# Layer 0's first weight chunk goes first, and TensorE reads its stationaries strided

### What does this kernel compute?

```python
# layer 0: a weight with a low-rank adapter, then a top-1 mixture of 8 experts of rank 16
base  = einsum('bsi,oi->bso', x, L0_cond_weight) + bias
h0    = base + 0.5 * einsum('bsr,or->bso', einsum('bsi,bir->bsr', x, lora_A[itok4]), lora_B)
logit = h0 @ route_w.T;  gate = one_hot(argmax(logit)) * max(logit)
x     = x + einsum('bser,eor->bso', gate[..., None] * einsum('bsd,erd->bser', h0, A), Bw)
# layer 1: the same frame, with W, adapters of rank 16, a base weight W_base + b_base and top-2 of softmax
x     = x + layer1(x)
```

### What was edited?

Layer 0's chunk 0 is issued ahead of layer 1's chunk 0, and its four products are the first after the zeros, of which there are 7 instead of 8. Chunks 1 to 3 of layer 0 keep their place. The copies into `w0_packed`, the tile and their two semaphores are gone: all sixteen stationaries are views of the landed chunk with a step of four elements (16 bytes), and TensorE waits on the transfer itself.

```diff
-        w0_packed = sb("w0_packed", [P, KC, KC, P])
...
-        WARM = 8
+        WARM = 7
...
+            def load_w0_cat0(k):
+                sp.dma_start(w0_cat0_n[:, k, :], w0_cat0[:, k, :]).then_inc(w0_cat0_in[k], 16)
+
+            load_w0_cat0(0)
             load_cat1_w1(0)
             sp.dma_start(labels_n[0:1, :, :], labels.rearrange("(a l) b -> a l b", a=1)).then_inc(labels_in, 16)
             for k in range(1, KC):
                 load_cat1_w1(k)
-            for k in range(KC):
-                sp.dma_start(w0_cat0_n[:, k, :], w0_cat0[:, k, :]).then_inc(w0_cat0_in[k], 16)
+            for k in range(1, KC):
+                load_w0_cat0(k)
...
                 side0 = w0_cat0_n[:, k, D:D + SIDE]
-                pe.wait_ge(w0_low_packed, k + 1)
+                left0 = w0_cat0_n[:, k, 0:D].rearrange("p (d c) -> p c d", c=KC)
+                pe.wait_ge(w0_cat0_in[k], 16)
                 for c in range(KC):
-                    if c == KC // 2:
-                        pe.wait_ge(w0_high_packed, k + 1)
...
-                    last = pe.matmul(bank[:, at:at + SIDE], w0_packed[:, k, c, :], side0,
+                    last = pe.matmul(bank[:, at:at + SIDE], left0[:, c, :], side0,
...
+            multiply_w0(0)
             for k in range(KC):
                 multiply_first_w1(k)
-            for k in range(KC):
+            for k in range(1, KC):
                 multiply_w0(k)
...
-            def pack_w0(k):        # ScalarE: blocks 0 and 1 of chunk k
-                act.wait_ge(w0_cat0_in[k], 16)
-                copy(w0_packed[:, k, 0:KC // 2, :], ...)
...
-            def pack_w0(k):        # VectorE: blocks 2 and 3 of chunk k
-                dve.wait_ge(w0_cat0_in[k], 16)
-                dve.tensor_copy(w0_packed[:, k, KC // 2:KC, :], ...)
```

More of the change, by code:

```diff
@@ L158, in adaln_ffn_kernel @@
         x_loaded = [sem(f"x_loaded_{i}") for i in range(2)]
-        w0_low_packed, w0_high_packed = (sem(n) for n in ("w0_low_packed", "w0_high_packed"))
         w0_cat0_in = [sem(f"w0_cat0_in_{k}") for k in range(KC)]
@@ L815, in high_first @@
                 copy(cat1_w1_s[HIGH][:, k, a:b], cat1_w1_n[:, k, a:b]).then_inc(cat1_w1_high, 1)
-            def pack_w0(k):
-                act.wait_ge(w0_cat0_in[k], 16)
-                copy(w0_packed[:, k, 0:KC // 2, :],
-                     w0_cat0_n[:, k, 0:D].rearrange("p (d c) -> p c d", c=KC)[:, 0:KC // 2, :]).then_inc(w0_low_packed, 1)
             for k in range(KC):
@@ L825, in _ @@
             copy(cat1_w1_s[HIGH][:, 0:KC:2, NB:NCAT], cat1_w1_n[:, 0:KC:2, NB:NCAT]).then_inc(cat1_w1_high, 1)
-            for k in range(KC):
-                pack_w0(k)
             act.wait_ge(w1_rest_in, 16)
@@ L1110, in sum_y @@
                                   b_base_all[:, :].rearrange("p (a b) -> p a b", a=2), ALU.add).then_inc(y_ready, 1)
-            def pack_w0(k):
-                dve.wait_ge(w0_cat0_in[k], 16)
-                dve.tensor_copy(w0_packed[:, k, KC // 2:KC, :],
-                                w0_cat0_n[:, k, 0:D].rearrange("p (d c) -> p c d", c=KC)[:, KC // 2:KC, :]
-                                ).then_inc(w0_high_packed, 1)
             def copy_last_y():
@@ L1125, in _ @@
                 low_w1(2 * k + 1, k, 0, NB)
-            pack_w0(0)
             low_w1(BASES_AT, slice(0, KC, 2), NB, NCAT)
-            for k in range(1, KC):
-                pack_w0(k)
             dve.wait_ge(const_step, 6)
```

### What did one profiled run look like?

How to read it: one execution, slowest core, us unless ns; L and a number is a source line. 1 busy time by engine, 2 the same in 40 slices (tenths; PEclk the granted TensorE clock), 3 DMA queues, 4 the chain that set the end, 5 groups by cost and what they waited for, 6 DMA issues and landing times.

```text
span 87.4 us, 1725 instructions
## 1 busy us (share of the span) xinstructions
PE 83.9 (96%) x580; PEld 82.8 (95%) x580; DVE 53.0 (61%) x207; ACT 35.0 (40%) x100; POOL 23.8 (27%) x52
## 2 busy tenths in 40 slices
PE   6999999999999999999999999999999999999970
PEld 6989999999999999999999999999999999999960
DVE  0064889465657963248499377559549479618730
ACT  5083886928235721331243140407131316024340
POOL 7999012898850022504000200400110200000000
PEclk9999999999999999999999999999999999999999
DMA  3899999971450099900007503030003003000333
GB/s 26 344 286 376 405 398 379 283 244 48 126 140 1 4 317 214 168 14 0 0 0 143 218 8 120 4 120 0 0 0 128 0 4 120 0 0 0 120 120 120
DMA packets 7031, 10.92 MB, mean 125 GB/s; under 512 B 744, under 2 KB 4328, under 8 KB 7022
## 3 DMA queue, kind: packets, MB, share of 16 engines
q1 hardware_dynamic: 6878, 10.68, 38.9%
q10 hardware_dynamic: 144, 0.13, 0.4%
HBM read 7.70 MB, written 2.10 MB: 112 GB/s over the span
## 4 chain that ended last, share of the span: by engine, by line
PE 96%; DVE 0%; issue 0%
PE acc L408 48%; PE layer L511 10%; PE layer L408 7%; PE acc L467 5%; PE bank_x_u L626 4%; PE acc L486 4%; PE bank_x_u L408 3%; PE layer L441 3%; PE acc L578 2%; PE layer L611 1%; PE layer L396 1%; PE bank_x_u L450 1%; PE bank_gated L441 1%; PE bank_gated L396 1%; PE acc L584 1%; PE acc L477 1%
## 5 line engine op out<-in xcount | busy, mean ns | idle before, releaser
L408 PE MATMUL acc<-m_b,x_t 128*128 128x408 f32 x84 | 17.7, 354 | 0.0
L408 PEld LDWEIGHTS acc<-m_b,x_t 128*128 128x128 f32 x84 | 15.1, 188 | 0.0
L408 PE MATMUL acc<-m_a,x_t 128*128 128x256 f32 x84 | 12.1, 284 | 0.0
L408 PEld LDWEIGHTS acc<-m_a,x_t 128*128 128x128 f32 x84 | 11.1, 189 | 0.1
L906 DVE TENSOR_TENSOR cat_w_s<-cat_w_n,cat_w_s 128x512 fp32r<-128x512 f32 (+2 forms) x11 | 6.3, 595 | 6.6 <-ACT cat_w_s L753 6.6
L511 PE MATMUL layer<-m,x_t 128*128 128x168 f32 x64 | 10.3, 306 | 0.0
L342 POOL CAST m_b<-lora_g 128x64 fp32r<-128x64 f32 x8 | 2.2, 271 | 28.9 <-PE acc L408 28.9
L511 PEld LDWEIGHTS layer<-m,x_t 128*128 128x128 f32 x64 | 9.4, 190 | 0.1
L753 ACT ACTIVATE x_t<-x_f 128x512 fp32r<-128x512 f32 x8 | 5.1, 632 | 8.4 <-DVE x_f L996 8.2
L408 PE MATMUL acc<-cat_w_s 128*128 128x392 f32 (+1 forms) x48 | 8.2, 316 | 0.0
L753 ACT ACTIVATE cat_w_s<-cat_w_n 128x512 fp32r<-128x512 f32 (+2 forms) x11 | 5.5, 547 | 5.0 <-DMA cat_w_n<-in_cat_w_dram 5.0
(11 more groups left out here) (123 smaller groups left out, 165.5 us busy)
## 6 DMA issues: line engine op xcount, KB each, us to landing
x_t<-in_x_turned_dram SPq DMA_DIRECT2D x4, 512.0 KB, 4.4
cat_w_n<-in_cat_w_dram SPq DMA_DIRECT2D x4, 452.0 KB, 4.9
out_dram<-y SPq DMA_DIRECT2D x7, 256.0 KB, 2.0
w_cat_n<-in_w_cat_dram SPq DMA_DIRECT2D x4, 340.5 KB, 7.6
g_stack<-g SPq DMA_DIRECT2D x3, 196.0 KB, 4.5
cat_w_n<-in_cat_w_dram SPq DMA_DIRECT2D x1, 512.0 KB, 9.0
lora_a_g<-in_lora_a_dram SPq DMA_DIRECT2D x8, 64.0 KB, 2.0
exp_b_n<-in_exp_b_dram SPq DMA_DIRECT2D x1, 512.0 KB, 7.9
```

What stands on the lines that cost most here:

```text
L408: last = pe.matmul(dst, left[a], right[b], start=start and n == 0, stop=stop and n == 2, skip_group_check=True)
```

### How fast was the old version?

| what | value |
|---|---|
| median of 3 runs | 88.69 us (88.67 to 88.91) |
| the profiled execution: its own time, its span | 89.14 us, 87.4 us |
| TensorE products busy; weight loads busy | 83.9 us (96%); 82.8 us (95%) |
| VectorE, ScalarE, GpSimd busy | 53.0, 35.0, 23.8 us |
| share of the chain that ended last | TensorE 96% |
| layer 1's chunks, KB of one transfer; layer 0's chunks | 452.0; 340.5 |
| issue to landing, layer 1's chunks, shortest, median, longest | 3.5, 4.9, 6.6 us |
| issue to landing, layer 0's chunks | 7.0, 7.6, 8.3 us |

### What did the forecast say?

TensorE was taken to bound the kernel, without a gap from 0.78 us on. One zeros product less, 0.22 us, minus 0.03 us for a small gap, gave about 0.2 us gain: 88.48 us, range 88.15 to 89.60.

### Did it help?

Run time went up by 3.8%.

The changed kernel takes 92.59 us (median of 4, 92.07 to 93.13) against 88.80 us of the kernel before in the same comparison: a ratio of 1.0375, 95% interval 1.0314 to 1.0436. It is slower. The profiled execution took 92.07 us, its span is 90.3 us; it is the fastest of the four, and the profiled execution of the kernel before (89.14 us) lies above its median, so the traces show 2.9 us of loss where the medians show 3.8.

The account below looks back on a forecast made before the run.

Parts of the forecast that it names:

- The sum: TensorE's line: one zeros product less gains 0.22 us, minus 0.03 us for a small gap, about 0.2 us faster; 88.48 us.
- The way to slower: Layer 0's strided weight loads outlast the 115 ns between records: 24 loads, some 50 ns each, 1.2 us; slower by over 0.3%: 0.32.
- Layer 1's chunks come 0.9 to 1.1 us later, and TensorE reaches them later too, so no new wait: Layer 1's transfers: chunks land some 0.9 to 1.1 us later, TensorE reaches them 0.9 to 1.4 us later, no new wait.
- One product of zeros less is worth about 0.2 us: TensorE's start: 0.44 us of useful work moved into the slow stretch is worth 0.22 us later, doubling unchanged.
- The moment at which TensorE's rate doubles: TensorE's start: rate doubles near 5.1 us, after a busy stretch since 0.78 us; expected at the same moment after the change.
- The dropped copies bring nothing: Layer 0's copies, 2.5 us of ScalarE and 1.5 us of VectorE, were hidden, so dropping them brings nothing.
- The first chunk was in time: Layer 0's chunk 0 lands near 3.95 us, 0.28 us earlier than the first chunk before; seven zeros end near 3.89.

### Why was the prediction wrong?

The kernel takes 3.75% more, and the main cause is the step: TensorE's loads of layer 0's stationaries (the operand that it takes in before a product) take longer than the products beside them when each of the 128 float32 lies 16 bytes from the next. A load's record grew from 189 to 330 ns, the distance between records at the fast rate (that after the doubling, which comes a few microseconds into the kernel) from 0.116 to 0.234 us. With the step put into the kernel before in place of the copies, and nothing else, the kernel was slower by 4.1% (interval 3.5 to 4.7%); with the step taken out of the changed kernel, 1.1% was left. With a step of 8 bytes in its place the changed kernel lost 1.1% too, as with no step, and a load's record was 198 ns.

- **The sum, with one gain of about 0.2 us on TensorE and no cost: the step that failed.** It put the stepped loads at nothing, which took for granted that they stay hidden beneath their products. They don't: 24 records at the fast rate, 0.118 us each, make 2.8 us.
- **The way to slower: right mechanism, wrong size.** It named loads that outlast the 115 ns of a record, at some 50 ns for each of 24 loads, 1.2 us. The excess is 118 ns. It came from an assumed 0.4 ns for each column. The one price at hand with a packed row beside it, ScalarE's stepped read (662 against 417 ns for 256 elements, about 1 ns for each), would have given some 120 ns for 128 columns; TensorE's load record grew by 141 ns, 1.1 ns for each column. The row with nearly the right price was quoted and then not used.
- **Layer 1's chunks come 0.9 to 1.1 us later, and TensorE reaches them later too, so no new wait: wrong.** Chunk 0 did come 0.7 us later, but chunk 1 landed at 7.1 us in the trace of the changed kernel and at 8.2 us in that with the step taken out, instead of 5.4 us; in all five traces with the new order it lies between the two. Without the step TensorE stood 1.7 us for it, and the kernel was 1.1% slower; with chunk 1's first products fed from chunk 0 instead (so with another output), it was 0.6% faster than the kernel before. In the profiled execution of the changed kernel only 0.25 us of the wait is left: its chunk 1 came 1.2 us earlier than in the trace without the step, and layer 0's chunk 0 kept TensorE busy 0.75 us longer.
- **One product of zeros less is worth about 0.2 us: right in sign.** The first real product began 0.43 us earlier. With neither step nor wait the new order gained 0.6% (0.1 to 1.1%), about 0.5 us: it agrees with the forecast, but the interval is too wide to give the size. The moment at which TensorE's rate doubles was misread: the two exact products behind the zeros take 0.68 us from start to start at the fast rate (5.84 to 6.52 us in the changed kernel) and not the 0.87 that the prediction worked out, so the 1.34 us that they took in the kernel before put the doubling near 5.7 us by estimate, and not near 5.1. What one product of zeros is worth doesn't hang on that.
- **The dropped copies bring nothing: right.** The old order without copies and without a step ran at 0.9992 (0.9952 to 1.0031) of the kernel before.
- **The first chunk was in time: right.** Forecast near 3.95 us, and TensorE's first product of it started at 3.90, with no gap behind the zeros.

### What carries over to other kernels?

A copy that lies off the critical path may be there to make a load cheap on an engine that is on it: before it is removed, compare the load with the product beside it, and take the price of a stepped read, as an estimate, from a row that has one. Here a step of 8 bytes instead of 16 was enough to keep the loads hidden (198 ns against 330). A layout made before the launch, with a block's columns side by side, needs neither copy nor step, though without the copies the kernel before got no faster. Moving a transfer to the front moved the others back, and not by its own size: look at when each of the next ones lands, and at what the critical engine has to do until then.

### What had not been expected of the hardware

- **The third large transfer lands late, whichever it is.** ScalarE's waits put 1.1 us between the first two of layer 1's chunks and 2.5 us between the second and the third in the kernel before (1.7 and 1.9 us in the trace of that order without copies, where the second was late too). In the changed kernel, with layer 0's chunk in front, the gap of 2.1 us lies between layer 1's chunks 0 and 1, which are now the second and the third transfer; with the step taken out it was 3.3 us. Over all eight traces the gap between the second and the third is 1.9 to 3.3 us. It isn't for want of bandwidth. In the changed kernel without the step, stretch by stretch (length, busy time of the engines, granted clock, share of the DMA engines, GB/s):

```profile
0.00:4.00 4.00, 3.22 (x15) 3.25 (x16) 0.00 (x0) 1.28 (x1) 3.42 (x15) 1.00 0.56 176
4.00:5.00 1.00, 1.00 (x9) 1.00 (x9) 0.00 (x0) 0.10 (x1) 0.94 (x3) 1.00 1.00 275
5.00:6.00 1.00, 1.00 (x8) 0.87 (x7) 0.65 (x2) 0.74 (x2) 1.00 (x1) 1.00 0.97 358
6.00:7.00 1.00, 1.00 (x7) 0.86 (x5) 0.34 (x1) 0.00 (x0) 1.00 (x1) 1.00 1.03 383
7.00:8.00 1.00, 0.19 (x2) 0.00 (x0) 0.00 (x0) 0.00 (x0) 1.00 (x1) 1.00 0.96 377
```

  By 8.0 us some 2.1 MB had been moved (the last column times the length of each stretch, summed), while the first three transfers together hold under 1.3 MB: so data of later transfers had been moved before the third was reported as landed. Why it is the third stays open.

- **The moment at which TensorE's rate doubles is not fixed.** Two kernels with the same start (seven zeros from 0.78 us on, then four packed products) took 1.19 us for those four products in one execution and 1.53 us in the other; at the slow rate, 1.2 GHz, they would take 1.89 us (8 records of 0.236 us, an estimate from the zeros), at 2.4 GHz 0.93. Split between the two rates, that is 0.5 us of slow work in the one and 1.2 us in the other: the doubling came some 0.7 us apart, though the engine had been busy without a break in both, and the granted clock reads 1.00 in both all the while: the level has to be read off the starts. The 0.34 us between 1.19 and 1.53 are what this shift cost; that it is behind the differences of a few tenths of a microsecond between executions of one kernel is likely, and not shown.
